# Moving layer-norm and dequantization steps in the last pair of an attention block, and scores in its prologue

**Trace summary.** One profiled execution on the slowest core, in us unless ns is written; L12 is line 12 of the kernel. 1 busy time (PEld: TensorE's weight loads), 2 busy tenths in 40 slices (PEclk: granted clock), 3 DMA queues, 4 the chain that ended last, 5 costly groups with the idle time before them and its releaser, 6 DMA issues.

```text
span 549.8 us, 8457 instructions
## 1 busy us (share of the span) xinstructions
PE 537.8 (98%) x3091; PEld 466.5 (85%) x3091; DVE 358.8 (65%) x710; ACT 271.3 (49%) x727; POOL 150.2 (27%) x205
## 2 busy tenths in 40 slices
PE   8999999999999999999999998999999999999997
PEld 8789888879988889988989886888888878888885
DVE  4688699977799977699876898678443422221122
ACT  3566777645577645577645477556342221111110
POOL 1002646542546523445612458110000000000000
PEclk9999999999999999999999999999999999999999
DMA  8844838877858866757746935422643102100002
GB/s 334 342 154 187 322 128 274 276 250 239 300 197 276 263 236 214 221 168 227 240 145 185 354 120 167 111 81 81 208 114 106 33 1 106 48 0 1 0 1 76
DMA packets 41926, 93.30 MB, mean 170 GB/s; under 512 B 4824, under 2 KB 15082, under 8 KB 41886
## 3 DMA queue, kind: packets, MB, share of 16 engines
q1 hardware_dynamic: 31982, 53.83, 28.6%
q10 hardware_dynamic: 6048, 22.02, 12.3%
q0 software_dynamic: 3856, 16.91, 9.4%
HBM read 73.75 MB, written 19.07 MB: 169 GB/s over the span
## 4 chain that ended last, share of the span: by engine, by line
PE 80%; DVE 13%; ACT 4%; issue 1%; POOL 1%; DMA 1%; DVEq 0%; ACTq 0%; POOLq 0%
PE ps_ring L1141 19%; PE ps_ring L1112 12%; PE ps_scores L1112 10%; PE ps_ring L1259 10%; PE ps_ring L1246 6%; PE ps_scores L1226 5%; PE ps_pt L1299 5%; PE ps_ring L1299 5%; PE ps_pt L1234 3%; DVE negmax L972 2%; ACT probs L716 1%; DVE pT L1026 1%; PE ps_ring L1180 1%; DVE oT L986 1%; DVE q3T L826 1%
## 5 line engine op out<-in xcount | busy, mean ns | idle before, releaser
L570 POOL TENSOR_SCALAR probs<-probs,rsums 128x256 f32<-128x256 f32 x128 | 62.0, 499 | 94.9 <-DVE rsums L977 94.8
L1141 PE MATMUL ps_ring<-hT,wqT 128*128 128x256 f32 x576 | 76.2, 286 | 0.0
L1259 PE MATMUL ps_ring<-woT,oT 128*128 128x512 f32 x288 | 72.5, 396 | 0.2 <-DVE oT L987 0.2
L1141 PEld LDWEIGHTS ps_ring<-hT,wqT 128*128 128x128 f32 x576 | 71.6, 191 | 1.0 <-DVE wqT L965 0.2
L716 ACT ACTIVATE probs<-ps_scores,negmax 128x256 f32<-128x256 f32 x128 | 58.7, 471 | 28.0 <-DVE negmax L972 27.9
L1112 PE MATMUL ps_ring<-x2T,wgu 128*128 128x512 f32 (+1 forms) x288 | 67.9, 390 | 0.0
L1259 PEld LDWEIGHTS ps_ring<-woT,oT 128*128 128x128 f32 x288 | 53.6, 188 | 13.3 <-DVE oT L987 0.8
L597 POOL TENSOR_TENSOR dq_q<-dq_q,dq_t 128x688 f32<-128x688 f32 (+2 forms) x27 | 41.1, 1523 | 83.0 <-DVE dq_q L887 82.9
L1112 PEld LDWEIGHTS ps_ring<-x2T,wgu 128*128 128x128 f32 (+1 forms) x288 | 53.2, 186 | 11.7
L1112 PE MATMUL ps_scores<-x2T,wgu 128*128 128x512 f32 (+1 forms) x240 | 56.4, 390 | 0.0
L1112 PEld LDWEIGHTS ps_scores<-x2T,wgu 128*128 128x128 f32 (+1 forms) x240 | 44.3, 185 | 10.0
(11 more groups left out here) (125 smaller groups left out, 943.9 us busy)
## 6 DMA issues: line engine op xcount, KB each, us to landing
woT<-wo_scratch ACTq DMA_DIRECT2D x42, 512.0 KB, 5.0
wo_scratch<-woT SPq DMA_DIRECT2D x12, 512.0 KB, 3.2
wgu_scratch<-dq_q SPq DMA_DIRECT2D x16, 344.0 KB, 4.0
st_gu<-wgu_scratch SPq DMA_DIRECT2D x20, 256.0 KB, 4.9
wq_raw<-in_L_xattn_Wq_dram SPq DMA_DIRECT2D x4, 768.0 KB, 8.2
wo_raw<-in_L_xattn_Wo_dram SPq DMA_DIRECT2D x1, 3072.0 KB, 18.3
dq_q<-_L_ffn_gate_qweight_dram SPq DMA_DIRECT2D x8, 344.0 KB, 5.7
dq_q<-in_L_ffn_up_qweight_dram SPq DMA_DIRECT2D x8, 344.0 KB, 4.9
```

Of the source, the lines that this page charges most:

```text
L570: op = nc.gpsimd.tensor_scalar(probs[:, u % 2, h], probs[:, u % 2, h], rsums[:, u % 2, h:h + 1], 1.0, ALU.mult, ALU.mult)
L1141: op = nc.tensor.matmul(dst, stationary(a, c), moving(b, c), start=(c == 0 and n == 0), stop=(c == DC - 1 and n == len(PASSES) - 1))
L1259: op = nc.tensor.matmul(bank, oT[:, u % 2, pa, j], woT[u // 2 % 2][:, j, pb], start=(j == 0 and n == 0), stop=(j == QT - 1 and n == len(PA ...
```

**Starting point.**

| | before |
| --- | --- |
| median of 3 executions | 551.22 us (550.05 to 551.41) |
| profiled execution: its time, its span | 551.6 us, 549.8 us |
| TensorE matmul busy | 537.8 us (98%) |
| VectorE busy | 358.8 us (65%) |
| ScalarE busy | 271.3 us (49%) |
| GpSimd busy | 150.2 us (27%) |
| chain that ended last: TensorE, VectorE, ScalarE | 80%, 13%, 4% |

**Computes.**

```python
# attention: 16 query heads, 4 key/value heads of 96; keys and values from [context, latents]
h = layernorm(x); hidden = concat([ctx, h], axis=1)
q, k, v = h @ Wq.T, hidden @ Wk.T, hidden @ Wv.T
x = x + tanh(g_xattn) * (softmax(q k^T / sqrt(96)) v) @ Wo.T
# feed-forward, 512 -> 1376 -> 512; w4 and z4 are unpacked from int32
W[k, n] = scales[g_idx[k], n] * (w4[k, n] - (z4[g_idx[k], n] + 1))     # gate, up and down
n = layernorm(x)
x = x + tanh(g_ffn) * (silu(n @ Wgate) * (n @ Wup)) @ Wdown
```

**Modification.** In the last pair, `N0` stands ahead of `V0`, `N1` between `V1` and `V2`, and `N2` at the end of unit 5. `T0` and `T1`, so far on GpSimd, run on VectorE, as `T2` did. The dequantization steps `D0`, `D1`, `D2` go from units 0 to 2 to units 4 to 6, and the transfers of the down and gate/up tiles are queued around them accordingly. In the prologue, `H0` stands ahead of `k1`, `S9` ahead of `o2` and `E9` ahead of `o4`. In the first pair `K2` follows `D6`. The warm-up at the start has ten transposes of the identity in place of eight.

```diff
 PRO_STEPS = """
-    H2 i8 v0 v1 v2 i2 H3 l V2 a V3 k0 k1 H0 H1 k2 V0 q0 q1 z K0 ...
-    Q1.0 S8 q11 o9 E8 Q1.1 o10 o11 V1 R8 n o0 o1 b Q1.2 o2 o3 S9 o4 o5 t E9""".split()
+    H2 i8 v0 v1 v2 i2 H3 l V2 a V3 k0 H0 k1 H1 k2 V0 q0 q1 z K0 ...
+    Q1.0 S8 q11 o9 E8 Q1.1 o10 o11 V1 R8 n o0 o1 b Q1.2 S9 o2 o3 E9 o4 o5 t""".split()
 FIRST_STEPS = """
...
-    P6 K0 D5 K1 K2 D6 O6 P7 Y5 S8 O7 E8 D7 Y6 Q1.0 Q1.1 Y7 R8 Q1.2 S9 E9""".split()
+    P6 K0 D5 K1 D6 K2 O6 P7 Y5 S8 O7 E8 D7 Y6 Q1.0 Q1.1 Y7 R8 Q1.2 S9 E9""".split()
 LAST_STEPS = """
-    V0 N0 R1 V1 D0 V2 N1 V3
+    N0 V0 R1 V1 N1 V2 V3
     P0 Q2.0 S2 E2 R2 O0 P1 F0 Q2.1
-    Q2.2 S3 D1 O1 E3 Y0 R3 W0 T0
-    P2 Q3.0 Q3.1 Q3.2 S4 D2 O2 E4 Y1 R4 T1
+    Q2.2 S3 O1 E3 Y0 R3 W0 T0
+    P2 Q3.0 Q3.1 T1 Q3.2 S4 O2 E4 Y1 R4
     P3 X0 X1 S5 O3 E5 Y2 R5 X2 X3
-    P4 S6 E6 R6 g0 O4 Y3 W1
-    P5 S7 E7 R7 u0 O5 Y4
-    P6 N2 g1 O6 Y5 W2 P7 T2 u1 h0 O7 w0 m0 Y6 X4 G h1 w1 X5 Y7 U m1 W3""".split()
+    P4 S6 E6 R6 g0 D0 O4 Y3 W1
+    P5 S7 E7 R7 u0 D1 O5 Y4 N2
+    P6 D2 g1 O6 Y5 W2 P7 T2 u1 h0 O7 w0 m0 Y6 X4 G h1 w1 X5 Y7 U m1 W3""".split()
-WARM_UP = 8
+WARM_UP = 10
...
                     load_gu(0)
                     load_gu(1)
+                    sp.wait_ge(w_out, 16 * FIRST_BLOCK[i])
+                    sp.wait_ge(ring_full, ring.done("Q3.2"))
+                    load_d(0)
+                    load_d(1)
+                    load_gu(2)
                 for g in range(FIRST_BLOCK[i], FIRST_BLOCK[i] + BLOCKS_IN[i]):
                     store_block(g)
                     if g + 2 < BLOCKS:
                         raw_block(g + 2)
+                    if last and g == FIRST_BLOCK[i]:
+                        load_gu(3)
...
                 if last:
-                    sp.wait_ge(w_out, 16 * BLOCKS)
-                    sp.wait_ge(ring_full, ring.done("Q3.2"))
-                    load_d(0)
-                    load_d(1)
-                    load_gu(2)
-                    load_gu(3)
                     load_d(2)
...
             load_res(0)
+            sp.wait_ge(w_out, 16 * BLOCKS)
             for n in range(GU_EARLY, NT):
...
-            def ffn_apply(k):
-                pool.wait_ge(f_rstd, k + 1)
-                for m in range(2):
-                    rows, col = x1n[:, 2 * k + m], 2 * k + m
-                    op = nc.gpsimd.tensor_scalar(rows, rows, mv[:, col, 0:1], rstd[:, col:col + 1], ALU.subtract, ALU.mult)
-                op.then_inc(f_ln, 1)
...
-                    elif step in ("T0", "T1"):
-                        ffn_apply(n)
...
-                    elif step == "T2":
+                    elif step[0] == "T":
                         ffn_norm_apply(n, x1n[:, 2 * n:2 * n + 2], x1n[:, 2 * n:2 * n + 2])
```

More of the change, by code:

```diff
@@ L70 @@
 PRO_STEPS = """
-    H2 i8 v0 v1 v2 i2 H3 l V2 a V3 k0 k1 H0 H1 k2 V0 q0 q1 z K0 q2 y q3 Z K1 q4 q5 K2 q6 q7 Q0.0 q8 o6 Q0.1 q9 o7 Q0.2 o8 q10
-    Q1.0 S8 q11 o9 E8 Q1.1 o10 o11 V1 R8 n o0 o1 b Q1.2 o2 o3 S9 o4 o5 t E9""".split()
+    H2 i8 v0 v1 v2 i2 H3 l V2 a V3 k0 H0 k1 H1 k2 V0 q0 q1 z K0 q2 y q3 Z K1 q4 q5 K2 q6 q7 Q0.0 q8 o6 Q0.1 q9 o7 Q0.2 o8 q10
+    Q1.0 S8 q11 o9 E8 Q1.1 o10 o11 V1 R8 n o0 o1 b Q1.2 S9 o2 o3 E9 o4 o5 t""".split()
 FIRST_STEPS = """
```

**Predicted.** TensorE was taken to bound the kernel (537.8 of 549.8 us are matmuls). Last pair 3.4 us plus prologue 1.3 us gave 4.7 us; with 0.3 us kept for new waits, 546.8 us, between 545.2 and 549.8.

**Effect.** About level: a run takes 0.31% more time than it did.

The changed kernel takes 552.78 us (median of 9 executions, 552.06 to 554.71) against 551.31 us before (9 executions, 550.05 to 552.98): a ratio of 1.0031, 95% interval 1.0016 to 1.0047, so slower by about 0.3%. The forecast was 546.8 us. The profiled execution took 554.71 us, the longest of the nine, with a span of 552.9 us (before 549.8) and a mean granted TensorE clock of 0.993 (before 1.000).

A forecast was written before the change was run, and what follows sets the result against it.

The forecast's parts named there:

- The waits that were to go: Last pair: TensorE's 1.8 us wait for GpSimd's normalisation and 1.4 us wait at the first value product would go.
- a third of a microsecond besides: Units 1 and 2: about a third of a microsecond of VectorE's other waits would go too.
- This half of the sum: Last pair: the waits taken away there would give 3.4 us of the 4.7 us in all.
- should cost nothing: Units 4 to 6: the dequantization lands where TensorE never waited and VectorE is half idle, at no cost.
- 0.3 us for all waits that might appear: Held back from the 4.7 us for waits replacing those removed, above all in the prologue's ScalarE queue.
- Units 1 and 2: about even: VectorE there loses two unpackings and gains two applications of the norm of 1.1 us each, about even.
- The prologue was forecast at 1.3 us: Prologue: earlier scores and transpose remove 0.5 us and most of two 0.7 us waits; warm-up costs up to 0.4.
- The feared slow way: Last pair: first statistics heading VectorE's queue before their rows land hold back value splits, about 553.5 us; slower had 0.06.

**Why the prediction was wrong.**

The main cause of the slowdown: in the last pair two VectorE steps were moved directly ahead of work that TensorE soon needs. The layer-norm statistics of the third pair of batches went ahead of VectorE's split of the probabilities of unit 6, which the value products of that unit need. The application of the norm to the second pair of batches went ahead of VectorE's maxima of unit 4, which the exponentials need, and the scores of the next unit need those. TensorE waited 2.87 and 1.68 us there, in place of the 1.36 and 1.80 us that the change took away, and in the nine executions of the changed kernel the granted clock had means of 0.993 to 0.997. With those two steps alone moved back, and everything else of the change kept, the kernel took 548.56 us, a ratio to the kernel before of 0.9960 (0.9947 to 0.9974), where the whole change has 1.0031 (1.0016 to 1.0047). That is still 1.8 us above the forecast; waits of 1.19 and 0.78 us in the last pair and of 1.7 us in the first pair, which the forecast did not have, are left in it.

- **The waits that were to go, went.** The forecast took 1.4 us off the first value product of the last pair, 1.8 us off the transposes that waited for GpSimd's normalisation, and a third of a microsecond besides (3.5 us; it wrote 3.4). Neither of the two waits is left; an application of the norm to a batch takes 0.54 us on VectorE in place of 2.08 on GpSimd. From the transposes of unit 0 to those of unit 3, with the second of the two still to come, the last pair took 24.0 us in place of 25.9. This half of the sum was right.
- **The step that failed: new VectorE work in units 4 to 6 "should cost nothing", since TensorE never waited there and VectorE is half idle.** The forecast said so of the dequantization, did not price the statistics that went there too, and kept 0.3 us for all waits that might appear; the two new ones in the last pair are 4.55 us. It judged the stretch by VectorE's share of busy time, but the order of its queue decides. Before the change the split of unit 6 came directly behind the addition of the projection, VectorE working without a gap, and TensorE started the value products just as it ended (362.92 us): there was no slack ahead of that split, whatever the average. The change put an unpacking (0.55 and 0.77 us) and the statistics (1.66 us) into that chain. A split of a weight tile earlier in the chain took 2.38 us in place of 1.2, while GpSimd's share of the dequantization ran at the same time. The split of unit 6 was ready 1.4 us later than before, and TensorE, by the waits already saved, came 1.5 us earlier: together the 2.87 us. With the statistics moved back alone that wait fell to 1.17 us and the time to 550.64 us; with the dequantization and its transfers moved back alone it fell to 1.41 us, but units 0 to 2 took 1.2 us longer again and the kernel took 552.08 us.
- **"Units 1 and 2: about even" was right for the sum and wrong for the place.** The forecast set two applications of the norm against two unpackings taken away there. But one application stands ahead of the maxima, and so of the exponentials that the next scores need, and TensorE, now 2.4 us earlier at these scores, waited 1.68 us. Moved behind the reciprocals, still on VectorE, that application left a wait of 0.77 us, and the kernel took 550.93 us. The remaining 0.77 us was hidden before, when TensorE came later.
- **The clock was not in the sum.** The mean of the nine clocks is 0.9946, so that by estimate (1 - 0.9946) x 551 = 3.0 us of full-speed work were lost, against 0.3 us before (mean 0.9995 of 46 executions). The traces give the same size. In the profiled execution of the change the clock fell to 0.50 behind both waits; the stretch with the first took 11.0 us, against 9.5 us in the kernel with the statistics moved back, which had the same wait and kept its clock, and the stretch with the second 11.8 us, against 10.2 us in the kernel with the application moved back. That is about 1.6 us for each fall, 3.1 us for both, as much as the whole difference of the two profiled executions (552.9 and 549.8 us): by their length alone the new waits about used up the gain, and the clock made the loss.
- **The prologue was forecast at 1.3 us and gave, with the first pair's small move, 0.8 us alone** (549.95 us, ratio 0.9985, 0.9976 to 0.9994). The transposes of the first probabilities came 2.3 us earlier, but 1.7 us went into a wait for GpSimd's normalisation, which stands behind a gather in GpSimd's queue. Nor are the 2.3 us only the waits that the forecast counted. The two more warm-up transposes, priced at up to 0.4 us, delayed the twelve weight transposes behind them by 0.04 us (a start at 6.21 in place of 6.17 us), and these took 1.48 in place of 2.37 us, since TensorE reached full speed sooner; in the seven profiled executions with ten warm-up transposes they take 1.47 to 1.71 us. Whether the two transposes did that is not shown, for there is one trace with eight.
- **The feared slow way did not happen.** The first statistics at the head of VectorE's queue delayed nothing that TensorE waited for.

Open is why the clock falls behind a wait in some executions and not in others: behind the 1.7 us wait of the scores and behind the 2.87 us wait it fell in the profiled execution of the change and did not in the profiled executions of the runs that kept one of them, while the 1.8 us wait of the kernel before is followed by a clock of 1.00. So it is shown that the falls came behind these waits and what each cost, not what decides between a fall and none.

**What to carry to other kernels.**

When an engine's queue is in order, price a moved step by what stands directly behind it: look, in the timeline, whether the next result that the bounding engine needs had any gap ahead of it, not how busy the engine is on average. A wait taken away moves everything behind it forward, so look for the next wait within the gained time before counting it as gain. And where TensorE bounds the kernel, a wait can cost more than its length: here waits of 1.7 and 2.9 us each cost about 1.6 us more, through the clock behind them, in part of the executions.

**What the runs showed of the hardware.**

- TensorE's granted clock fell to 0.50 behind single waits of 1.68 and 2.87 us in a stretch where it was otherwise fully busy; six value products then took 2.64 and 2.60 us in place of 1.58, and each stretch about 1.6 us longer than with the same wait and the clock at 1.00. The execution with both falls has a mean clock of 0.993.
- A VectorE subtraction of two SBUF tiles, 1.22 us by its median, took 2.38 us while GpSimd multiplied a block of 128x512 (1.32 us). With the dequantization moved out of that stretch it took 1.21 us.
